# Unread products in TensorE's pauses over the first two graphs of a two-layer graph network

**Profiler page.** The page is one execution under the profiler, slowest core; times in us unless marked ns, Lnnn a source line. Parts: engine busy times, 40 slices in busy tenths (PEclk is TensorE's granted clock), DMA queues, the critical chain, the costliest instruction groups (busy, mean ns, idle before and its releaser), DMA issues.

```text
span 572.6 us, 15745 instructions
## 1 busy us (share of the span) xinstructions
PE 542.6 (95%) x5318; PEld 453.1 (79%) x5318; DVE 434.9 (76%) x914; ACT 403.5 (70%) x905; POOL 453.3 (79%) x677
## 2 busy tenths in 40 slices
PE   5678999999999999999999999999999989999986
PEld 4577888888888888888888888888888867887643
DVE  5447778787788878787888887878877887786754
ACT  3654877777777777777778777777787757666544
POOL 7453788988888888988888889888888867788464
PEclk9989999999999999999999999999999999999989
DMA  6056666756766666666766667667666557553631
GB/s 219 20 121 142 152 166 163 173 144 178 187 149 168 171 155 172 168 152 178 183 150 166 166 156 171 157 164 176 155 160 166 123 142 201 136 146 100 136 91 55
DMA packets 68001, 87.03 MB, mean 152 GB/s; under 512 B 8529, under 2 KB 43345, under 8 KB 67922
## 3 DMA queue, kind: packets, MB, share of 16 engines
q1 hardware_dynamic: 67776, 86.02, 59.5%
q10 hardware_dynamic: 146, 0.01, 0.0%
HBM read 26.23 MB, written 8.39 MB: 60 GB/s over the span
## 4 chain that ended last, share of the span: by engine, by line
PE 77%; SPq 6%; issue 5%; POOL 4%; DVE 3%; DMA 3%; ACT 2%; DVEq 0%; POOLq 0%; ACTq 0%
PE F L1344 26%; PE S L1460 10%; PE T L1510 10%; PE OD L1524 9%; PE OD L1540 9%; PE X L1344 7%; SPq L242 5%; PE X L1381 2%; DMA stacks<-shift_rows 2%; PE X L1474 1%; POOL pT L468 1%; PE X L1437 1%; PE X L1371 1%; POOL x_lo L389 1%; POOL x_lo L425 1%
## 5 line engine op out<-in xcount | busy, mean ns | idle before, releaser
L1075 DVE TENSOR_REDUCE top<-S 128x2 f32<-128x512 f32 x248 | 171.5, 691 | 55.8 <-PE S L1460 50.8
L468 POOL TENSOR_TENSOR pT<-pT,wT 128x512 f32<-128x512 f32 x126 | 161.9, 1295 | 16.4 <-ACT pT L732 13.4
L1460 PE MATMUL S<-stacks 98*128 98x256 f32 x496 | 109.2, 302 | 4.0 <-DVE top L1075 3.7
L732 ACT ACTIVATE T<-T 128x512 f32<-128x512 f32 x124 | 72.8, 587 | 38.8 <-PE T L1510 38.7
L732 ACT ACTIVATE pT<-T 128x512 f32<-128x512 f32 x126 | 75.0, 595 | 35.7 <-PE T L1510 35.5
L1510 PE MATMUL T<-stacks 100*128 100x256 f32 x500 | 93.9, 290 | 3.2 <-DMA stacks<-shift_rows 2.5
L1083 DVE TENSOR_TENSOR pT<-T,wT 128x512 f32<-128x512 f32 x124 | 85.2, 687 | 10.7 <-ACT T L732 7.6
L1460 PEld LDWEIGHTS S<-stacks 98*128 98x128 f32 x496 | 75.6, 190 | 19.8 <-issue 13.7
L1510 PEld LDWEIGHTS T<-stacks 100*128 100x128 f32 x500 | 72.5, 190 | 7.0 <-DMA stacks<-shift_rows 3.9
L1540 PE MATMUL OD<-pT,V 128*32 128x256 f32 x1024 | 70.3, 388 | 0.0
L1524 PE MATMUL OD<-pT,ones 128*32 128x256 f32 x1024 | 70.0, 390 | 0.2 <-DVE pT L1083 0.2
(11 more groups left out here) (157 smaller groups left out, 1510.1 us busy)
## 6 DMA issues: line engine op xcount, KB each, us to landing
stacks<-parts SPq DMA_DIRECT2D x384, 128.0 KB, 2.4
x_in<-in_x SPq DMA_DIRECT2D x32, 256.0 KB, 3.3
adj_nat<-in_adj SPq DMA_DIRECT2D x32, 256.0 KB, 2.9
adj_tr<-in_adj_T SPq DMA_DIRECT2D x32, 256.0 KB, 3.0
out<-y_out SPq DMA_DIRECT2D x32, 256.0 KB, 2.8
stacks<-c_rows SPq DMA_DIRECT2D x32, 16.0 KB
stacks<-shift_rows SPq DMA_DIRECT2D x32, 16.0 KB
w<-in_L_gnn_W_fc SPq DMA_DIRECT2D x1, 256.0 KB, 3.0
```

What stands on the lines that cost most here:

```text
L468: nc.gpsimd.tensor_tensor(pT[:, h, :, :], pT[:, h, :, :], wT[k % 2][:, :, :], ALU.mult).then_inc(pooled_sb, 1)
L732: nc.scalar.activation(dst, halves(t_bank(k, h)), ACT.Exp).then_inc(e_sb, 1)
L1075: nc.vector.tensor_reduce(top1[k % 2][:, :, column:column + 1], halves(s_bank(k, h)), AX.X, ALU.max).then_inc(top1_sb, 1)
L1460: op = pe.matmul(halves(s_bank(k, h))[:, t, :], stacks[k % 2][0:SHIFT_ROW, 0, r, g, P * t:P * t + P], stacks[k % 2][0:SHIFT_ROW, 1, r, g, ...
```

**Timings so far.**

| | before |
|---|---|
| median of 3 runs | 573.32 us |
| profiled execution, its own time | 574.42 us |
| its span | 572.6 us |
| TensorE matmul busy | 542.6 us (95%) x5318 |
| VectorE, ScalarE, GpSimd busy | 434.9, 403.5, 453.3 us |
| chain that ended last | TensorE 77% of the span |
| mean granted TensorE clock | 0.991 |

**Reference program.**

```python
# layer 0, one head
fp = x @ W_fc + b_fc
q = fp @ w_q + b_q;  k = fp @ w_k + b_k
masked = q + k.T + (1 - adj) * -1e9
masked = where(masked >= 0, masked, 0.01 * masked)
x = softmax(masked) @ fp + x
# layer 1, 8 heads of 32
Q, K, V = x @ W_q + b_q, x @ W_k + b_k, x @ W_v + b_v
scores = Q @ K.T / sqrt(32) + a[:, None] + c[None, :] + b_g + log(adj + 1e-9)   # a, c = x @ w_g halves
x = softmax(scores) @ V + x
```

**Change tried.** A helper `keep_busy(bank, n)` issues n float32 products of the identity (128x128) with a 128x128 tile of ones into a PSUM bank. It is called with 4 and 6 in `prepare` and at seven places in the order of the start, 40 products in all. Nobody reads their results. `prepare` waits for the identity earlier, and for the four readers of `S` before it ends.

```diff
                 pe.matmul(S[:, :], ones[0:1, :], row0[:, :], start=True, stop=True).then_inc(s_wrow, 1)
+                pe.wait_ge(s_ident, 1)
+                keep_busy(O, 4)
                 pe.wait_ge(s_cols, 16)
                 for t in range(FT):
                     op = pe.matmul(D[:, 0:2], bfc_col[:, t:t + 1].to_broadcast([P, P]), wqk_col[:, t, :], start=(t == 0), stop=(t == FT - 1))
                 op.then_inc(s_dots, 1)
-                pe.wait_ge(s_ident, 1)
+                keep_busy(O, 6)
+
+                pe.wait_ge(s_u, 2 * FT)
                 pe.wait_ge(s_w0lo, 2)
+
+            def keep_busy(bank, n):
+
+                for _ in range(n):
+                    pe.matmul(bank[:, 0:P], ident[:, :], ones[:, :], start=True, stop=True)
...
             project0(0, 0)
             project0(0, 1)
+            keep_busy(S, 4)
             key_row(0)
             project0(1, 0)
             project0(1, 1)
+            keep_busy(S, 5)
             key_row(1)
+            keep_busy(S, 3)
             transpose_p0(0)
+            keep_busy(S, 5)
             combine0(0, 0)
             combine0(0, 1)
             transpose_p0(1)
             project0(2, 0)
+            keep_busy(S, 4)
             keys(0, 0)
...
             node_values(0, 0)
             node_values(0, 1)
+            keep_busy(S, 4)
             key_row(2)
+            keep_busy(S, 5)
             keys(1, 0)
             c_row(0)
```

**Effect.** The kernel now needs 0.99% less time.

Nine runs of the changed kernel took 568.03 us (median; 565.3 to 570.0), nine of the kernel before beside them 573.92 us (570.14 to 575.37). The ratio is 0.9901, with a 95% interval of 0.9874 to 0.9929: about 5.9 us, 1.0%, faster. The profiled execution took 569.18 us, with a span of 567.4 us.

The account below looks back on a forecast made before the run. At the start a serial chain through TensorE, VectorE, ScalarE and GpSimd bounds, later TensorE. Gains of 5.8 us, less filler delay of up to 1 us, were put at about 4.6 net: 573.3 - 4.6 = 568.7 us, range 566.5 to 573.0.

Parts of the forecast that it names:

- The early gain reaches the end: From 114 us on TensorE is busy 444.86 of 458 us, so whatever the first 45 us give up should reach the end.
- The terms up to graph 0's keys: Gains on graph 0's chain: first projection 1.3 us, second 1.0, key row and transposes 0.8, combination 1.3; fillers may delay up to 1.
- The price of a filler: A 128-column unread product was estimated at 0.5 us at the low clock rate and 0.25 us at the high one.
- The term of 1.4 us at the keys of graph 1: Six products at 36.59 us, slow after a long near-pause, would gain 1.4 us from fillers holding the high rate.
- The strongest way to the other side: Rate doesn't rise before the first combination; filler groups overrun their pauses by some 5 us, ending at 578 us; slower 0.08.

**Why the prediction was right, and where one of its terms was not.**

**The cause.** The kernel is 5.9 us faster (573.92 to 568.03 us, ratio 0.9901) because the matmuls of graph 0, which stand one after another on the path that fills the pipeline, run at 2.4 and not at 1.2 GHz. The twelve split products of the first projection take 1.46 us and not 2.93, and graph 0's keys begin at 23.62 and not at 26.71 us. With products only in the five pauses of graph 0, and neither the ten ahead of it nor the nine ahead of graph 1's keys, the kernel keeps most of it (0.9908, interval 0.9875 to 0.9941; against a larger set of runs of the kernel before it would be 0.994). With the ten ahead of it alone the granted clock falls back to 0.59 and 0.55 between 16 and 24 us, and the ratio is 0.9978 (0.9935 to 1.0021). With all 40 products at their places but two columns each, the combination of graph 0 takes 2.93 us at a clock of 0.50, and the ratio is 0.9979 (0.9939 to 1.0019). With nothing kept but the nine ahead of graph 1's keys and the changed waits, it is 0.9993 (0.9963 to 1.0023). The first transposed score begins at 51.28 to 52.07 us in the profiles of the three kernels that have 128-column products in graph 0's pauses, and at 54.05 to 57.09 us in the five profiles without them.

The Trainium skill, "TensorE: Matmul & The Clock Gate", section "Part 1: The HAM clock gate", describes the half rate as the default state, which sustained matmul activity releases. The trace agrees on the factor, 2.93 against 1.46 us for the same twelve products, and on the release: they are fast where the ten fillers ran just ahead of them.

**The early gain reaches the end: right.** I argued that TensorE, busy for 444.86 of 458 us later on, would pass on whatever the start gives up. From the first transposed score to the end, eight profiled executions took 512.9 to 517.3 us; before and after the change it was 515.5 and 516.1 us. The spread of 4.4 us doesn't go with the fillers and is a good part of the spread of the totals. From 44 to 500 us the granted clock is 1.00 in all eight; what it loses on record lies ahead of that and after 500 us.

**The terms up to graph 0's keys: right in sum.** I put 1.3 us on the first projection, 1.0 on the second, 0.8 on key row and transposes and 1.3 on the combination, less up to 1.0 for fillers that delay the first projection: 3.4 us. (All gains, 5.8 us, less 1.0 make 4.8; the 4.6 us forecast had 0.2 us more taken off, for which I named no cost.) Measured were 3.09 us at the start of graph 0's keys (26.71 to 23.62 us). The delay was 1.05 us on the chain (7.79 to 8.84 us), a little over the 1.0 allowed, and 1.9 us in the kernel with the ten ahead alone, where they ran at the low rate for longer. The first projection and its delay together gave 0.43 us, the first key row and the second projection 1.24 more, the transposes 0.39, and the combination with the wait behind it 1.03, less than the 1.3 forecast. The 3.09 us are not the same for every execution: in one profile of a kernel with the start of the kernel before, the second projection was fast without any filler, and graph 0's keys began at 25.12 us.

**The price of a filler: right.** I estimated 0.5 us at the low rate and 0.25 at the high one; eight records, four products, took 2.08 and 1.06 us.

**The term of 1.4 us at the keys of graph 1: right for one execution only.** I read the slow products at 36.59 us as a fixed cost of the kernel before, which the fillers ahead of them would remove. A second profile of the unchanged kernel had these keys at 35.09 us and at the high rate. In the first, graph 4's features were taken up 1.5 us later, TensorE worked 0.41 us in the 3.3 us ahead of these keys, and the granted clock behind was 0.50. In the other seven profiles these keys ran at the high rate, in two of them with a slow graph 0 and no filler near. So the slow keys were no fixed cost, and a slow stretch can lie elsewhere: with the ten ahead of graph 0 alone one came at 40 us (granted clock 0.58 from 40 to 44 us). The fillers ahead of graph 1's keys do nothing that shows when they stand alone (0.9993, interval 0.9963 to 1.0023); beside the others they may bring some 1.4 us in the average (568.06 us with them, 569.47 without). How often the kernel before falls into the slow case wasn't counted; its mean granted clock ran from 0.976 to 1.000 over 31 runs, against 0.994 to 1.000 over nine after the change.

**The strongest way to the other side: seen in one group, without the loss.** I had feared that all fillers would run slowly and overrun by some 5 us. Without the preparation's ten, the first pause group did take 1.71 us on the chain in a pause of 0.94 us, and the key row came 0.56 us late; the rate was high by then, and graph 0's keys still began 2.0 us earlier than before.

**The size.** 4.6 us were predicted and 5.9 measured (the interval of the ratio is 4.1 to 7.2 us of 573.92). The profiled pair differs by 5.81 us at the first transposed score; against the second profile of the kernel before it is 2.77 us. Both are single executions, and the ratio of the runs is the better measure. That the forecast came near is in part luck: without the term of 1.4 us it would have been 3.2 us, outside that interval, and how the 5.9 us divide between graph 0 and what follows in an average run isn't shown.

**What to carry to other kernels.**

Where a pipeline fills through a serial chain of short matmul blocks, compare the time of one block at the start with the same block later; a factor of two there was the clock in this kernel, and unread products in the pauses between the blocks bought it back, with groups that about fit their pauses at the high rate. Fill the pauses themselves: a burst ahead of the chain alone was lost again before the chain was through. Before counting a slow stretch as a fixed cost, take a second profile of the same kernel.

**What the runs showed of the hardware that was not expected.**

- The granted clock in the profile reads 1.00 from 4 to 28 us of the kernel before, while twelve products of 258 columns take 2.93 us at 7.79 and twelve of 256 columns 1.62 us at 26.71 us. In the kernel with the preparation's group alone, once the rate had been high and was lost, it reads 0.59 and 0.55. At the start of these traces, the duration of a known block tells the rate, and the recorded clock doesn't. The Trainium skill, "TensorE: Matmul & The Clock Gate", section "Seeing it yourself", warns that the trace's events of the clock gate were seen to be unreliable; here the trace agrees, with 1.00 on record over the 2.93 us.
- Two executions of the unchanged kernel agree to 0.02 us from 7.79 to 27 us and begin the first transposed score 3.04 us apart (57.09 and 54.05 us). By 38 us they are 2.2 us apart, after one load that was taken up 1.5 us later and keys at the low rate behind the longer pause; the rest isn't traced.
- Transposes follow the clock as products do: four of 128x128 took 1.11 us in the kernel before and 0.66 us after the change.
